# Spectral layers: a sequence's tail over two more steps, last products written tile by tile

**Trace summary.** One profiled execution on the slowest core, in us unless ns is written; L12 is line 12 of the kernel. 1 busy time (PEld: TensorE's weight loads), 2 busy tenths in 40 slices (PEclk: granted clock), 3 DMA queues, 4 the chain that ended last, 5 costly groups with the idle time before them and its releaser, 6 DMA issues. The chain is left out here.

```text
span 3855.1 us, 66978 instructions
## 1 busy us (share of the span) xinstructions
PE 2748.5 (71%) x15772; PEld 2053.8 (53%) x15773; DVE 2302.9 (60%) x7419; ACT 1732.5 (45%) x4685; POOL 1374.4 (36%) x1758
## 2 busy tenths in 40 slices
PE   4777777750995541598688888896777777777768
PEld 2555555540885431587455565553555555555554
DVE  4776777661443543244555556455777777777764
ACT  3665665520332210233454555523666666666642
POOL 2222222216001434200477776613444444444421
PEclk9777777755998775799688888986988988988988
DMA  5000000001111010111000000000000000000000
GB/s 158 1 1 1 1 1 1 1 1 46 40 39 36 25 17 26 41 41 51 9 7 9 6 9 6 16 24 0 0 0 1 0 0 1 0 1 1 0 1 22
DMA packets 74229, 61.55 MB, mean 16 GB/s; under 512 B 11620, under 2 KB 66628, under 8 KB 73511
## 3 DMA queue, kind: packets, MB, share of 16 engines
q1 hardware_dynamic: 65448, 42.00, 3.7%
q0 software_dynamic: 8576, 17.58, 1.7%
HBM read 34.70 MB, written 24.84 MB: 15 GB/s over the span
## 5 line engine op out<-in xcount | busy, mean ns | idle before, releaser
L1896 POOL TENSOR_SCALAR grp_e<-grp_e,grp_inverse 128x256 f32<-128x256 f32 (+1 forms) x512 | 381.8, 764 | 154.7 <-DVE grp_inverse L2114 154.0
L2015 ACT ACTIVATE grp_e<-grp_s_all,grp_low 128x256 f32<-128x256 f32 (+1 forms) x512 | 229.3, 449 | 248.6 <-DVE grp_low L2094 245.6
L2464 PE MATMUL spec_ps_w<-ident,spec_last 128*128 128x128 f32 x256 | 90.3, 456 | 247.4 <-DVE spec_last L2693 247.4
L2094 DVE CUSTOM_DVE_ANT_0 grp_s_all<-grp_ps_s,grp_table 128x256 f32<-128x256 f32 (+1 forms) x512 | 172.9, 355 | 100.1 <-PE grp_ps_s L1947 77.4
L682 PE MATMUL moe_ps_n<-ident,moe_row 128*128 128x128 f32 x148 | 45.0, 304 | 245.9 <-DMA moe_row<-slots_in 245.0
L749 DVE TENSOR_TENSOR moe_hiddenT<-moe_silu,moe_ps_b 128x512 f32<-128x512 f32 x146 | 100.3, 687 | 199.7 <-PE moe_ps_b L690 191.5
L2464 PEld LDWEIGHTS spec_ps_w<-ident,spec_last 128*128 128x128 f32 x256 | 65.8, 316 | 286.9 <-DVE spec_last L2693 286.9
L1947 PE MATMUL grp_ps_s<-grp_xT,grp_qT 64*128 64x256 f32 (+1 forms) x1024 | 172.9, 420 | 27.3 <-DVE grp_low L2094 26.5
L1109 PE MATMUL mix_ps_t<-ident,mix_p_all 128*128 128x128 f32 x384 | 110.6, 346 | 112.9 <-DVE mix_p_all L1377 112.6
L1087 PE MATMUL mix_ps_s<-mix_kx,mix_qT 128*128 128x144 f32 (+1 forms) x532 | 181.2, 433 | 9.4 <-ACT mix_qT L1196 8.6
L1202 ACT ACTIVATE mix_p_all<-mix_s_all,mix_low_all 128x128 f32<-128x128 f32 (+1 forms) x265 | 119.4, 451 | 150.1 <-DVE mix_low_all L1318 149.7
(11 more groups left out here) (367 smaller groups left out, 8341.5 us busy)
## 6 DMA issues: line engine op xcount, KB each, us to landing
moe_row<-slots_in SPq DMA_DIRECT2D x150, 64.0 KB, 1.7
slots_out<-moe_out SPq DMA_DIRECT2D x144, 64.0 KB, 1.6
slots_in<-zeros SPq DMA_DIRECT2D x1, 4800.0 KB, 18.5
moe_w<-in_moe_w SPq DMA_DIRECT2D x2, 2048.0 KB, 10.3
slots_in<-moe_rows_in,moe_slot_now POOLq DMA_INDIRECT x128, 2.2
out<-x SPq DMA_DIRECT2D x1, 2048.0 KB, 8.7
one_found<-slots_out,one_slot_now POOLq DMA_INDIRECT x76
grp_found<-slots_out,grp_slot_now POOLq DMA_INDIRECT x64
```

What stands on the lines that cost most here:

```text
L1896: pool.tensor_scalar(e[:, t, h, 0:keys(t)], e[:, t, h, 0:keys(t)], inverse[:, t, h:h + 1], None, ALU.mult).then_inc(shared.sem, 1)
L2015: act.activation(e[:, t, h, 0:keys(t)], s_all[:, h % 4, 0:keys(t)], ACT.Exp, bias=low[:, t, h:h + 1], scale=-1.0, accum_out=total[:, t, h: ...
L2094: dve.tensor_tensor_reduce(s_all[:, h % 4, 0:keys(t)], ps_s[score_bank(t, h // 2, fronted)][h % 2][:, 0:keys(t)], table[:, h, P * t:P * t ...
L2464: end = pe.matmul(ps_w[:, 0, t * P:(t + 1) * P], last[:, i, t, :], sign[:], start=(i == 1), stop=(i == 3))
```

**Old kernel.**

| what | value |
|---|---|
| median of 3 runs | 3863.41 us (3863.04 to 3863.72) |
| profiled execution, its time and its span | 3856.89 us, 3855.1 us |
| steps of the spectral stage, first and last turn | 2659.7 us to 3734.3 us |
| busy in the stretch 3200 to 3700 us | TensorE 377.05 us, VectorE 386.13 us, ScalarE 309.80 us, GpSimd 210.44 us |
| granted TensorE clock in that stretch | 0.90 |

**Task.**

```python
def _attention(x, aw, ab, pw, pb):
    qkv = (x @ aw + ab).reshape(B, S, H, 3 * HD)          # H = 16, HD = 8
    q, k, v = jnp.split(qkv, 3, axis=-1)
    qk = _hamilton(_to_quaternion(q), _to_quaternion(k))   # parts: x, difference along s, roll along d, cos(x)
    qkv_p = _hamilton(qk, _to_quaternion(v))
    f = jnp.fft.fftn(qkv_p.astype(jnp.complex64), axes=(-3, -2))
    out = jnp.fft.ifftn(f * _spectral_filter(S), axes=(-3, -2)).real
    a = out[..., 0] * (1.0 + 0.1 * _modulation(S))
    return a.reshape(B, S, E) @ pw + pb

def _layer(x, p):
    x = x + _attention(_layernorm(x, ln1w, ln1b), aw, ab, pw, pb)
    h = _layernorm(x, ln2w, ln2b)
    h = jax.nn.gelu(h @ fw + fb, approximate=False) @ mw + mb
    return x + h
```

**Modification.** The second half of a layer moves from p-1 to p-2, and the projection back and its addition from p to p-1; one step is added at the end. The orders of all four programs change with it, and the waits that protect shared banks (`ps_n`, `ps_y`) follow. In `multiply_last`, input and output are walked tile by tile, so that the writes are contiguous and the two factors are read with a stride of two elements.

```diff
--- before.py
+++ after.py
@@ -2223,7 +2223,8 @@
                 body(Place(layer, j * 2 + u, u))
         for c in range(SEQS - 4, SEQS):
             at(layer * SEQS + c)
-    at(H1.STEPS)
+    for g in range(2):
+        at(H1.STEPS + g)
 
 
 def strided(tile, *dims):
@@ -2442,12 +2443,12 @@
                 pool.tensor_tensor(shift[:], less[:], rstd[:], ALU.mult).then_inc(done.sem, 1)
 
             def body(p):
+                if p.on(2).real():
+                    differences(p.on(2))
                 if p.on(3).real():
                     power(p.on(3), mv_a, mv_a_done, veps_a, less_a, rstd_a, shift_a, pow_a, xn_a_done)
-                if p.on(2).real():
-                    differences(p.on(2))
-                if p.real():
-                    power(p, mv_c, mv_c_done, veps_c, less_c, rstd_c, shift_c, pow_c, xn_c_done)
+                if p.on(-1).real():
+                    power(p.on(-1), mv_c, mv_c_done, veps_c, less_c, rstd_c, shift_c, pow_c, xn_c_done)
 
             steps_of_all_layers(pool, body)
 
@@ -2466,7 +2467,7 @@
                 end.then_inc(w_mm.sem, 1)
 
             def turn_normal_c(p):
-                pe.wait_ge(a_ev.sem, a_ev.at(min(p.g + 2, H1.STEPS - 1) if isinstance(p.g, int) else p.g + 2, 1))
+                pe.wait_ge(a_ev.sem, a_ev.at(min(p.g + 4, H1.STEPS - 1) if isinstance(p.g, int) else p.g + 4, 1))
                 for t in range(ST):
                     pe.wait_ge(xn_c_done.sem, xn_c_done.at(p.g, t + 1))
                     end = pe.transpose(ps_n[:, t * P:(t + 1) * P], xn_c[:, t, :], ident[:])
@@ -2474,7 +2475,7 @@
 
             def turn_normal_a(p):
                 pe.wait_ge(a_ev.sem, a_ev.at(p.g - 1, 1))
-                pe.wait_ge(c_ev.sem, c_ev.at(max(p.g - 3, -2) if isinstance(p.g, int) else p.g - 3, 1))
+                pe.wait_ge(c_ev.sem, c_ev.at(max(p.g - 5, -2) if isinstance(p.g, int) else p.g - 5, 1))
                 for t in range(ST):
                     pe.wait_ge(xn_a_done.sem, xn_a_done.at(p.g, t + 1))
                     end = pe.transpose(ps_n[:, t * P:(t + 1) * P], xn_a[:, t, :], ident[:])
@@ -2490,6 +2491,7 @@
                           start=True, stop=False, skip_group_check=True)
 
             def back(p):
+                pe.wait_ge(y_add.sem, y_add.at(p.g - 1, 1))
                 pe.wait_ge(m_add.sem, m_add.at(p.g - 2, 1))
                 bias(proj_b, p)
                 pe.wait_ge(filtered.sem, filtered.at(p.g, 1))
@@ -2508,8 +2510,8 @@
                                         start=True, stop=True)
                     end.then_inc(h_mm.sem, 1)
 
-            def out(p, added):
-                pe.wait_ge(y_add.sem, y_add.at(added, 1))
+            def out(p):
+                pe.wait_ge(y_add.sem, y_add.at(min(p.g + 1, H1.STEPS - 1) if isinstance(p.g, int) else p.g + 1, 1))
                 pe.wait_ge(m_add.sem, m_add.at(p.g - 1, 1))
                 bias(mp_b, p)
                 for b in range(HB):
@@ -2533,27 +2535,28 @@
                           stop=True).then_inc(d_mm.sem, 1)
 
             def body(p):
-                here, ahead, behind = p.real(), p.on(2).real(), p.on(-1).real()
+                here, ahead, behind = p.real(), p.on(2).real(), p.on(-2).real()
+                if p.on(-1).real():
+                    back(p.on(-1))
+                if ahead:
+                    turn_normal_a(p.on(2))
                 if here:
                     turn(p)
-                if behind:
-                    turn_normal_c(p.on(-1))
-                if here:
-                    to_frequencies(p)
-                if ahead:
-                    turn_normal_a(p.on(2))
-                if behind:
-                    hidden(p.on(-1))
-                if here:
-                    back(p)
                 if ahead:
                     project(p.on(2), 0)
                     project(p.on(2), 1)
+                if here:
+                    to_frequencies(p)
+                if behind:
+                    turn_normal_c(p.on(-2))
+                if ahead:
                     project_differences(p.on(2), 0)
                 if behind:
-                    out(p.on(-1), p.g if here else p.g - 1)
+                    hidden(p.on(-2))
                 if ahead:
                     project_differences(p.on(2), 1)
+                if behind:
+                    out(p.on(-2))
 
             steps_of_all_layers(pe, body)
 
@@ -2617,24 +2620,25 @@
                     act.activation(hT[:, 2 * i:2 * i + 2, :], ps_h[i][:], ACT.Gelu).then_inc(h_ev.sem, 1)
 
             def body(p):
-                here, ahead, behind = p.real(), p.on(2).real(), p.on(-1).real()
+                here, ahead, behind = p.real(), p.on(2).real(), p.on(-2).real()
+                if ahead:
+                    scale(p.on(2), rstd_a, shift_a, pow_a, a_tr, xn_a, xn_a_done)
+                if behind:
+                    scale(p.on(-2), rstd_c, shift_c, pow_c, c_tr, xn_c, xn_c_done)
+                if ahead:
+                    normal_a(p.on(2))
                 if here:
                     turned(p)
-                if behind:
-                    normal_c(p.on(-1))
-                if ahead:
-                    normal_a(p.on(2))
-                if behind:
-                    gelu(p.on(-1))
                 if ahead:
                     evict(p.on(2))
+                if behind:
+                    normal_c(p.on(-2))
+                if ahead:
                     differences(p.on(2), 0)
                     turns_of(p.on(2))
                     differences(p.on(2), 1)
-                if p.on(3).real():
-                    scale(p.on(3), rstd_a, shift_a, pow_a, a_tr, xn_a, xn_a_done)
-                if here:
-                    scale(p, rstd_c, shift_c, pow_c, c_tr, xn_c, xn_c_done)
+                if behind:
+                    gelu(p.on(-2))
                 if ahead:
                     cosines(p.on(2))
 
@@ -2687,11 +2691,11 @@
 
             def multiply_last(p):
                 dve.wait_ge(w_mm.sem, w_mm.at(p.g - 1, 1))
-                for n, v in enumerate((strided(rows[:, p.u, 2, :], [ST * HD, 2], [ST, D], [1, ST]),
-                                       strided(odd[:, p.u, 3, :], [5 * SEQ, 2], [ST, D], [1, ST]))):
+                for n, v in enumerate((strided(rows[:, p.u, 2, :], [ST * HD, 2], [1, ST], [ST, D]),
+                                       strided(odd[:, p.u, 3, :], [5 * SEQ, 2], [1, ST], [ST, D]))):
                     dve.wait_ge(hamilton.sem, hamilton.at(p.g, 7 + n))
-                    dve.tensor_tensor(last[:, 2 * n:2 * n + 2, :, :].rearrange("p i t d -> p i d t"),
-                                      comp[:, 2 * n:2 * n + 2, :].rearrange("p i (d t) -> p i d t", t=ST), v,
+                    dve.tensor_tensor(last[:, 2 * n:2 * n + 2, :, :],
+                                      comp[:, 2 * n:2 * n + 2, :].rearrange("p i (d t) -> p i t d", t=ST), v,
                                       ALU.mult).then_inc(hamilton.sem, 1)
 
             def part_turns(p):
@@ -2735,23 +2739,23 @@
                 dve.tensor_tensor(two(p), attn_y, two(p), ALU.add).then_inc(m_add.sem, 1)
 
             def body(p):
-                here, next_one = p.real(), p.on(1).real()
+                next_one, behind = p.on(1).real(), p.on(-1).real()
                 if next_one:
                     product(p.on(1), 0)
                 if p.on(3).real():
                     statistics_a(p.on(3))
                 if next_one:
                     product(p.on(1), 1)
-                if here:
-                    filter_rows(p)
+                if behind:
+                    add_attention(p.on(-1))
                 if next_one:
                     product(p.on(1), 2)
-                if here:
-                    add_attention(p)
+                if behind:
+                    statistics_c(p.on(-1))
                 if next_one:
                     product(p.on(1), 3)
-                if here:
-                    statistics_c(p)
+                if p.real():
+                    filter_rows(p)
                 if next_one:
                     outer(p.on(1))
                     inner(p.on(1))
@@ -2759,8 +2763,8 @@
                     part_turns(p.on(2))
                 if next_one:
                     components(p.on(1))
-                if p.on(-1).real():
-                    add_gelu(p.on(-1))
+                if p.on(-2).real():
+                    add_gelu(p.on(-2))
                 if next_one:
                     multiply_last(p.on(1))
```

**Predicted.** TensorE was to set the spectral step: 13.1 + 2.4 new idle - 0.6 clock = 14.9 us. From 3863.4 us, 64 x (17.0 - 14.9) = 134 us less, plus 5 at the end: 3734 us, between 3670 and 3795.

**Outcome.** Change in run time: -3.2%.

The changed kernel takes 3736.11 us (median of 4 runs, 3730.95 to 3742.66) against 3863.22 us before (median of 4 runs too): 127 us less, a ratio of 0.9676 with a 95% interval of 0.9657 to 0.9694. The profiled execution took 3742.66 us, its span is 3740.9 us.

The account below looks back on a forecast made before the run.

Parts of the forecast that it names:

- The forecast step: One spectral step (one sequence in one layer): 17.0 us before, 14.9 us after, set by TensorE, 64 steps in a row.
- the forecast end: The further step added at the end of the spectral stage: costs some 5 us.
- VectorE's two waits go: Spectral step: VectorE's waits for the frequencies and the projection back, 1.8 us each, should go, leaving 13.4 us.
- VectorE doesn't set the new step, TensorE does: Spectral step: VectorE needs 12.7 us with shorter last products, TensorE 14.9 us, so TensorE sets the step.
- A new idle time of TensorE of 2.4 us, behind eviction, table load and GELU: TensorE before the output product: idles for second eviction (0.51), table load (1.28) and first GELU half (0.59).
- The last products, 1.05 to 0.69 us each: VectorE's last products: contiguous writes bring each towards 0.69 us, 0.7 us less for both.
- TensorE's work of 13.1 us, and 0.6 us of it back from the clock as the idle time gets shorter: TensorE's step: 13.1 us own work; the turn's slow first matmuls give 0.6 us back after a shorter idle.
- The rival: Round through GELU closes with cosines' table load and both scalings: 17.2 us a step, 3880 us; slower by over 0.2%: chance 0.05.

**Why the prediction was right.**

The forecast of 3734 us met 3736 us. The forecast step was 14.9 us, measured 15.06; the forecast end 5 us, measured 5. The mechanism held: VectorE's waits go, and TensorE, with a new wait behind GELU, sets the step. That the sum came within 2 us is in part luck, since the terms did not all hold as well as their sum.

**Main cause: a shorter closed round in each step, 15.06 us instead of 17.03.** Before, a spectral step was one closed round: last products, turn, copy, transform, filter, projection back, addition, rest of VectorE's step, last products. The new schedule opens it by taking the projection back a step later, and contiguous writes shorten a link. Neither part alone is the cause: with the writes alone made contiguous the old kernel lost 71 us, with the new schedule alone 81 us, with both 127 us. When unused matmuls keep TensorE's clock at or near full in both kernels, the change is still worth 96 us (3773.65 to 3678.04 us). The other 31 us come and go with the clock: filling the idle time won 90 us in the kernel before, where each step ran 3.4 us at half clock, and 58 us in the changed one, where 25 of 59 steps ran 7 us at half clock. Not shown is how the 81 us of the schedule divide between the later projection back and the new orders within a step; of these only the filter's place on VectorE was tried alone, and it is worth 22 us.

**VectorE's two waits go: right.** The forecast took both of them, 1.8 us a step each, out of VectorE's step. The wait for the frequencies, at the filter, fell from 1.8 us to 0.01 us, that for the attention's projection back from 1.8 us to nothing.

**VectorE doesn't set the new step, TensorE does: right.** The forecast had VectorE at 12.7 us and TensorE at 14.9. VectorE idles 2.2 us a step before the addition behind the output product. With the filter moved back to its old place in the changed kernel, its wait of 2.2 us a step returned, but only 22 us were lost. With GELU replaced by a copy, so that no table is loaded, VectorE worked without a pause at 12.6 to 13.0 us a step and the kernel took 3587.5 us.

**A new idle time of TensorE of 2.4 us, behind eviction, table load and GELU: right in the sum, by two errors that cancel.** It waits 1.9 us there, because the bias product runs in that time (0.69 us), and another 0.6 us for VectorE's addition of the output product, since the projection back writes into the same bank; this second wait was not in the sum. Together 2.5 us.

**The last products, 1.05 to 0.69 us each: right in size (0.68 us), wrong in worth.** The forecast gave them to VectorE, which was not to set the step, and so nothing to the time. With the strided writes put back alone the changed kernel took 3779.3 us, 43 us more. In 33 of 56 steps TensorE then waited up to 0.3 us for them before the turn, and more steps became long. This is the step of the forecast that failed: it would have given 14.9 us a step with the strided writes as well, where 15.60 was measured. It did no harm to the time, since the change has the contiguous writes.

**TensorE's work of 13.1 us, and 0.6 us of it back from the clock as the idle time gets shorter: near in size, wrong in form.** At full clock the step is 13.8 us with 2.5 us idle, so the work is 11.3 us; of the forecast's 13.1 us (the old step less its 3.9 us idle) some 1.5 us were the price of the half clock, as the old step fell from 17.0 to 15.6 us when the idle time was filled. The mean of 15.06 us less 2.5 is 12.6, where 12.5 was forecast. The clock gave back 31 us / 64 = 0.5 us. The forecast had a little less low clock in each step; instead steps became two kinds, 13.8 to 14.6 us and 16.1 to 16.8 us with 7 us at half clock. The low clock still costs the changed kernel 58 us at least, as filling the idle time shows. The Trainium skill ("TensorE: Matmul & The Clock Gate", section "A second HAM failure mode: psum-queue depth-cycling") tells of a kernel in which frequent short idle times between groups of matmuls let the clock swing between its two levels. This case's trace agrees: idle times of 1.9 and 0.6 us a step, and 0.91 as the mean granted clock; with 0.46 and 0.8 us, in the kernel with a copy in place of GELU, it was 1.00.

**The rival:** a round through GELU that also takes in the cosines' table load and the scalings, at 17.2 us a step (3880 us), didn't arise: ScalarE is busy for 278 of 400 us, and TensorE waited for its scaling only 1.0 us in 58 steps.

**What to carry to other kernels.**

When a software pipeline waits on a round trip inside its step, take the result one step later, and then look for the round that closes next: here TensorE through GELU and a shared PSUM bank. Judge whether an engine sets the step by moving a wait, not by its busy share; the wait that came back at the filter cost a sixth of its length (22 us of 2.2 us in each of 64 steps). Where the clock of TensorE falls after each pause, a shorter pause can be worth more than its length (with contiguous writes alone the pause was 0.65 us shorter and the step 1.2 us), and a few unused matmuls in the pause show by how much.

**What the runs showed of the hardware.**

- TensorE's clock: adding work made both kernels faster. 12 unused 128x128 float32 matmuls a step (2.8 us) in a pause of 3.9 us took 90 us off 3863.6 us, and the granted clock went from 0.90 to 1.00; 6 of them (1.6 us) in a pause of 1.9 us took 58 us off 3736.1 us, with 0.91 to 0.99.
- Pauses of 1.9 and 0.6 us in a step of 13.8 us went with stretches of 7 us at half clock in 25 of 59 steps; the other 34 had the same pauses and no such stretch. Before, a pause of 3.9 us brought a stretch of only 3.4 us, but in every step. What decides between the two was not tested.
- VectorE, float32, 128x512 elements: 1.05 us with writes 512 bytes apart and contiguous reads, 0.68 us with contiguous writes and reads two elements apart, as much as with everything contiguous (0.68 us). The Trainium skill ("SBUF — State Buffer", in the note on cache lines in "Door 1: The DMA port swizzle") says that on-chip memory is accessed in lines of 16 bytes and that at least two accesses in a line hide its latency. The measurement agrees: a stride of two elements costs nothing, one of 128 elements costs half as much again. The strided writes also run over only two elements before they step back, and no run separates that from the stride.
